# Running the first latent steps of a second attention layer inside the last iterations of the layer before it, with filler products on TensorE

## The edit

Step -1 of the second latent layer is placed by the same table behind pairs 0, 1 and 2 of iteration 17 (two slots each), so that its slots stand ahead of `out_factors`, `out_norm` and `finish` of the last batch on their engines where these come at a later pair; `run_phase` for that layer starts at step 0. The steps placed ahead get calls of `keep_busy` of their own, by a table of kind and step, where steps -4 to -2 had none; they write bank 3 in steps -3 and -2 and bank 5 in step -1. The tile `mx` is allocated with the first group of tiles, as step -1 writes it.

```diff
-         (NB, 3): ((-2, 3, SLOTS),)}
-REST = -1
+         (NB, 3): ((-2, 3, SLOTS),), (NB + 1, 0): ((-1, 0, 2),), (NB + 1, 1): ((-1, 2, 4),),
+         (NB + 1, 2): ((-1, 4, SLOTS),)}
+REST = 0
+BUSY_AHEAD = {("un_t", -3): 8, ("latent", -3): 4, ("latent_t", -3): 7, ("k", -3): 4, ("un_t", -2): 4, ("latent", -2): 4,
+              ("latent_t", -2): 4, ("un_t", -1): 3}
...
+        mx = [sb(f"mx{n}", [P, KT, MH]) for n in range(2)]
...
                     if ok(i + off):
-                        if i <= 0 and (L or i >= REST):
+                        if i < REST and not L:
+                            keep_busy(mxp[0] if i < -1 else st[0], BUSY_AHEAD.get((kind, i), 0))
+                        elif i <= 0:
                             keep_busy(st[0], BUSY_FILL.get(kind, 0) if i < -1 else BUSY_FIRST.get(kind, 0) if kind == "max_t" or i < 0 else 0)
...
-        mx = [sb(f"mx{n}", [P, KT, MH]) for n in range(2)]
```

## The computation

```python
def reference(...):
    x = L0_attn_x                                    # (16, 256, 128)
    x = x + 0.5 * _L0_ffn_ref(_layernorm(x, axis=-1), ...)   # latent attention, then experts
    x = x + _L0_attn_ref(_layernorm(x, axis=-1), ...)        # multi-query attention
    x = x + 0.5 * _L0_ffn_ref(_layernorm(x, axis=-1), ...)
    return x

def _L0_ffn_ref(x, ...):
    x = x + mla_attention(rmsnorm(x, norm1_w), Wq, Wdkv, Wuk, Wuv, Wo, ln_g, ln_b)
    x = x + moe(rmsnorm(x, norm2_w), gate_w, gate_b, W1, b1, W2, b2)
    return x

def mla_attention(x, ...):                           # 16 heads of 8, latent of 64
    q = (x @ Wq.T)...
    latent = layernorm(x @ Wdkv.T, ln_g, ln_b)
    k, v = (latent @ Wuk.T)..., (latent @ Wuv.T)...
    q, k = apply_rope(q), apply_rope(k)
    ...                                              # causal softmax(q k) v, times Wo

def _L0_attn_ref(x, ...):                            # 8 query heads of 64, one key/value head
    ...                                              # softmax(q k) v, times Wo
    return layer_norm(out, out_norm_w, out_norm_b)
```

## Baseline

| | |
|---|---|
| time, median of 3 | 1140.59 us (1136.96 to 1140.59) |
| profiled execution | 1139.48 us, span 1137.8 us |
| mean granted TensorE clock | 0.981 of full speed |
| TensorE busy | 1078.6 us, 95% of the span |
| VectorE / ScalarE / GpSimd busy | 795.4 / 681.2 / 634.6 us |
| chain that ended last, by engine | PE 69%, DVE 13%, issue 7%, ACT 4%, POOL 4%, DMA 2% |

### Its profile

The page is one execution under the profiler, slowest core; times in us unless marked ns, Lnnn a source line. Parts: engine busy times, 40 slices in busy tenths (PEclk is TensorE's granted clock), DMA queues, the critical chain, the costliest instruction groups (busy, mean ns, idle before and its releaser), DMA issues.

```text
span 1137.8 us, 28542 instructions
## 1 busy us (share of the span) xinstructions
PE 1078.6 (95%) x9513; PEld 740.0 (65%) x9513; DVE 795.4 (70%) x2362; ACT 681.2 (60%) x1893; POOL 634.6 (56%) x1206
## 2 busy tenths in 40 slices
PE   8999999999999998999999999789999999999995
PEld 4567677666557765777777776446666767655774
DVE  3778888886434436888888888377888888743443
ACT  4367776775612216888888888326777777661221
POOL 6578888885624551122222222647898888662554
PEclk9999999998999999999999999689999999999998
DMA  5443453342064622000000000132344234206461
GB/s 158 105 131 106 129 163 82 85 100 69 31 213 152 225 77 68 1 2 1 0 0 0 0 1 1 38 75 59 66 99 107 70 90 107 69 31 219 151 226 63
DMA packets 54155, 95.89 MB, mean 84 GB/s; under 512 B 5966, under 2 KB 38170, under 8 KB 54032
## 3 DMA queue, kind: packets, MB, share of 16 engines
q1 hardware_dynamic: 47120, 77.27, 25.0%
q0 software_dynamic: 6912, 17.06, 4.0%
HBM read 36.23 MB, written 25.03 MB: 54 GB/s over the span
## 4 chain that ended last, share of the span: by engine, by line
PE 69%; DVE 13%; issue 7%; ACT 4%; POOL 4%; DMA 2%; SPq 1%; ACTq 0%; DVEq 0%; POOLq 0%
PE bank L881 6%; PE bank L1294 6%; PE bank L1285 6%; PE bank L903 6%; PE bank L1713 5%; DVE mla_mx L674 5%; PE bank L869 5%; PE bank L1728 4%; PE bank L857 4%; PE bank L912 4%; PE bank L1697 3%; PE bank L794 3%; PE bank L1753 3%; ACT mqa_pr L1522 2%; PE bank L1719 2%
## 5 line engine op out<-in xcount | busy, mean ns | idle before, releaser
L509 ACT ACTIVATE mla_pr<-bank 128x512 f32<-128x512 f32 x384 | 208.3, 594 | 122.1 <-PE bank L857 121.7
L674 DVE TENSOR_REDUCE mla_mx<-bank 128x2 f32<-128x512 f32 (+1 forms) x384 | 246.6, 683 | 46.9 <-PE bank L881 43.0
L433 POOL TENSOR_SCALAR_AFFINE_SELECT mla_pr<-mla_pr 128x256 f32<-128x256 f32 (+1 forms) x384 | 179.0, 484 | 60.5 <-ACT mla_pr L509 54.5
L1522 ACT ACTIVATE mqa_pr<-bank,mqa_nmax 128x256 f32<-128x256 f32 x256 | 117.9, 482 | 0.6
L869 PE MATMUL bank<-neg,ident_bf 128*128 128x256 bf16 (+1 forms) x384 | 100.8, 314 | 15.3 <-DVE mla_mx L674 14.3
L881 PE MATMUL bank<-stack 60*128 60x256 f32 (+1 forms) x1024 | 108.2, 311 | 0.0
L1221 DVE TENSOR_SCALAR moe_h<-bank,moe_w 128x512 f32<-128x512 f32 x44 | 32.9, 748 | 99.6 <-PE bank L1285 99.6
L881 PEld LDWEIGHTS bank<-stack 60*128 60x128 f32 x1024 | 72.4, 188 | 45.0 <-issue 34.8
L1529 ACT ACTIVATE mqa_pt<-bank 128x512 f32<-128x512 f32 x128 | 78.0, 609 | 37.2 <-PE bank L1713 36.0
L903 PE MATMUL bank<-mla_pr,va 128*32 128x256 f32 (+1 forms) x2048 | 97.8, 332 | 2.6 <-POOL mla_pr L433 2.4
L857 PE MATMUL bank<-stack 62*128 62x256 f32 (+1 forms) x1024 | 92.3, 279 | 1.5 <-ACT mla_pr L509 1.5
(11 more groups left out here) (201 smaller groups left out, 2321.3 us busy)
## 6 DMA issues: line engine op xcount, KB each, us to landing
stack<-mla_parts SPq DMA_DIRECT2D x128, 256.0 KB, 4.5
moe_rows<-sorted_rows SPq DMA_DIRECT2D x20, 784.0 KB, 4.8
moe_w<-in_experts SPq DMA_DIRECT2D x22, 578.0 KB, 5.8
sorted_rows<-spare SPq DMA_DIRECT2D x8, 784.0 KB, 3.9
X<-middle SPq DMA_DIRECT2D x3, 512.0 KB, 6.2
moe_rows<-sorted_rows SPq DMA_DIRECT2D x2, 528.0 KB, 5.1
sorted_rows<-mla_rows,mla_pos POOLq DMA_INDIRECT x64, 2.7
middle<-moe_o,moe_ids POOLq DMA_INDIRECT x44, 3.7
```

The costliest lines, as they stand in the source:

```text
L433: ins = pool.affine_select(out=view, in_=view, compare_op=ALU.is_ge, fill=0.0, base=0, pattern=[[0, heads], [1, P]], channel_multiplier=-1)
L509: act.activation(pr[:, 2 * v + half, :], st[half][:, :], ACT.Exp, scale=MSCALE)\
L674: dve.tensor_reduce(mx[b % 2][:, t, half * HH + h:half * HH + h + heads], heads_of(mxp[half], v), AX.X, ALU.max, negate=True).then_inc(S.m ...
L1522: ins = act.activation(pr[:, h % PR4, t, :], sp_[p % 2][m][:, t * SEQ:(t + 1) * SEQ], ACT.Exp, bias=nmax[:, h, t:t + 1], accum_out=sums[:, ...
```

## Expected

Between 715 and 750 us a chain passing from engine to engine was taken as the bound, with TensorE at its lower clock. 5 + 2.5 - 1 gave 6.5 us less: 1134.0 us, range 1130 to 1140.

## Timing with the edit

New time over old: 0.9951, so close to no change.

The changed kernel takes 1134.71 us (median of 14, 1130.68 to 1139.19) against 1140.93 us for the kernel before (median of 14, 1135.84 to 1145.64). The ratio is 0.9951, 95% interval 0.9936 to 0.9966: 5.6 us less, 3.9 to 7.3 by the interval.

What follows compares the result with a forecast made beforehand.

Steps and rivals of the forecast that it cites:

- within half a per cent: Outcome class of the whole kernel's time: within half a per cent of the kernel before, given a chance of 0.32.
- faster: Favoured outcome class for the whole kernel's time, given a chance of 0.6.
- clock term: TensorE pieces on the chain, 718 to 750 us, about 15 us, shrink by 7 if the clock holds; 5 us counted.
- order term: Third step's row normalization on VectorE no longer stands behind the last batch's output normalization; 2.5 of 3.5 us counted.
- The filler's cost: In the first two latent steps, 35 products, 8 us against waits of some 7 us, charged at 1 us.
- What was said to follow: The pipeline behind carries the shift to the end; last output sum, 2.1 us, moves to where GpSimd has slack.
- The way to the other side: Clock falls anyway; 35 products cost 17 us against 7 us of waits; kernel near 1148 us; slower given 0.08.

## Review

### Why the prediction came out near, and which of its sizes did not

**The cause.** The changed kernel took 1134.7 us against 1140.9, 5.6 us less (3.9 to 7.3), where 1134.0 had been forecast. The gain arises in one stage, from the first latent transpose of the second latent layer to the transpose of its first row maxima: 42.18 and 44.00 us in two traces before, 36.88 and 36.90 after. Two things cause it. The third batch's normalization no longer stands behind the output normalization of the layer before, and TensorE no longer runs the stage at half clock. With the new order alone the kernel took 1138.65 us (3.2 us less, 0.9 to 5.6); with the filler products alone it took 1135.82 us (4.8 us less, 2.5 to 7.1). The drop is 0.49%, so by a hair it lies in the class of "within half a per cent", which was given 0.32, and not in the favoured one, faster, at 0.6; the interval reaches into both.

**The clock, right as a mechanism.** The forecast was that 35 products without a reader would keep TensorE at the upper of its two clock levels. There are two in these traces: by stretches of 1 us from 710 to 760 us the clock reads 1.00 or 0.50 in all eight, and values between only where it changes over. The products do keep it up: the granted clock was 0.80 from 715 to 720 us and 0.50 from 725 to 745 before, and is 1.00 from 715 to 740 after; the time at half clock in the stage fell from 27 to 3.4 us (each 5 us stretch counted as twice what its clock lacks to 1.00). The value products behind the first wait take 1.08 us, not 1.97. The median clock of whole executions says which part of the change does it: 0.980 before, 0.98 with the order alone, 0.989 with the filler alone and 0.989 with both. That products without a reader hold the clock as useful ones do rests on this: with all 35 of them it is 1.00 between 730 and 735 us in three traces (both of the changed kernel, and the filler alone), and without them 0.50 and 0.79 in the two of the kernel before and 0.50 with the order alone. What sets the clock, and how long a wait has to be for it to fall, the runs don't show.

**The size of the clock term, too large by the traces.** It was set at 5 us: 15 us of TensorE pieces on the chain of waits, all taken to run at half clock and to become fast, would save 7, of which links of GpSimd and VectorE were to take over 2. In the traces, the kernels without the filler need 11.06, 11.89 and 13.16 us from the first to the second latent transpose, and those with it, in part or in whole, 10.30 to 10.43: 0.6 to 2.9 us less. From the second to the third, where TensorE is at half clock before, the filler brings 0.75 us in either order. That makes 1.4 to 3.6 us, net of the filler's own cost, against 4 net in the forecast. Two things in the traces fit the smaller size. Of the TensorE pieces on the chain, 14.0 us between 718 and 750, some 2.8 us ran at full clock already before (722 to 724.8, and from 748.7 on), and a dip at 740.3 to 744 us keeps 3.4 us at half clock after; only some 8 us could get faster, which by the ratio 1.08 to 1.97 is 3.5 us (an estimate from these pieces). And between the second and the third transpose the chain leaves TensorE early: GpSimd's unbroken run of small operations up to the third batch's scale factors takes 7.4 us before (730.79 to 738.20) and after (729.45 to 736.81), and TensorE's clock moved only its start. So a faster TensorE waits: 2.01 us before the third transpose, and 5.32 us where only the filler is added. A kernel with the order and only the 8 products ahead of the first latent transpose shows how little the clock is worth there: its clock is low from about 722.7 to 733 us, and its stage is only 0.66 us longer than with all 35. The medians, with intervals of 2.3 us either way around 4.8, are too coarse to settle this size.

**The size of the order term, too small.** It was set at 2.5 of the 3.5 us between the scale factors and the normalization, because TensorE was thought to arrive only at 740. With the order alone, the time from the second to the third transpose fell from 15.48 us (in both traces before) to 12.38, by 3.1 us. All of it lies between the third batch's scale factors and its transpose: 4.52 us in both traces before and with the filler alone, 1.43 with the order alone. TensorE's arrival was no bound: it stood waiting for the normalization from 738.2 us on with the order alone, where the clock came back at 735, and from 736.2 with both parts. The stretch from the third transpose to the row maxima fell too, from between 15.36 and 15.64 us to 14.82, another 0.5 to 0.8. In it TensorE spent 5.5 to 5.9 us at half clock in the three traces with the old order and 3.6 with the order alone or both parts (mean clock 0.81 to 0.82, and 0.88). That may be the reason, but no run separates the two. So the order is worth 3.6 to 3.9 us in the stage. The two errors have opposite signs: 4 plus 2.5 was forecast, and 1.4 to 3.6 plus 3.6 to 3.9 found. That the sum held is in part luck.

**The filler's cost, small, but not measured by itself.** One us was charged, for 8 us of products in waits of some 7 us. The size of one product, 0.23 us at full clock and 0.49 at half, is that of the products of this form which the kernel before already has. Eight of them took 1.83 us on its chain of waits, at a clock of 1.00 (start, length, what), and three took 1.46 us on the timeline of TensorE, at 0.50:

```profile
756.69 1.83 PE bank L912 x8
```

```profile
738.85 1.46 PE L912 MATMUL bank<-neg,ident_bf 128*128 128x512 bf16 x3
```

Thus 35 make 8 us. The six longest waits of the first two latent steps add up to 5.6 us in the trace before (1.96, 0.62, 1.23, 0.73, 0.37 and 0.71), so the premise was somewhat off. That they widen with the clock up shows in two of them: the 1.23 us ahead of the first normalized latent's transpose were 1.69 with only the first wait filled, at a clock of 1.00, and the 0.37 us ahead of the second latent transpose were 0.83 in the changed kernel, beside four products of 1.03 us. But the eight products in the first wait took 1.89 of its 1.96 us, the first transpose started at 716.18 us with and without them, and the product behind it started 1.14 us later instead of 1.06. What the other products delay can't be told apart from what their clock gives. TensorE's busy time rose by 3.9 us, from 1078.6 to 1082.5 (and from 1068.2 to 1072.1 in the second pair of traces), far less than the 8 us of 35 products, as the real work got faster meanwhile (eight value products in 1.08 us in place of 1.97).

**What was said to follow, right.** The shift passes down the pipeline: the maxima of batch 1 come 15.46 us behind those of batch 0 before and 15.48 after, so the output sum that moved to just before the fourth step (751.72 to 754.05 us in the first trace after) delays nothing there; one operation later GpSimd is idle for 3.94 us, up to 758.97. And it reaches the end: from the first maxima to the end of the span it took 379.1 and 379.4 us in the two traces before and 379.4 in the second one after; in the first one after, two dips of the clock made it 384.4. The way to the other side, a clock that falls all the same, didn't occur: only a short dip is left, at 740 to 745 us with a clock of 0.66, in both traces of the changed kernel.

**What stays open.** How the 5.6 us divide is known only roughly: the parts by themselves add up to 8.0 us by the medians, and their intervals allow that they simply add. By the medians the filler is the larger part, by the traces of the stage the order is. Nor is the last dip explained. With 8 more products in the wait before the third latent transpose it moved to about 734 to 737 us, and the kernel took 1135.7 us, the same.

### What to carry to other kernels

When an engine runs at half clock, ask first which chain sets the pace once it is fast; the gain of a higher clock ends there, here at GpSimd's 7.4 us of work up to the scale factors. Where two layers overlap, look for work of the layer that ends standing in program order ahead of the first operations of the next: here, by the traces, moving it behind them was worth as much as the clock, or more. And compare one stage, from one fixed event to another, over two traces of each kernel, since whole spans can hide a gain of half a per cent.

### What the runs showed of the hardware that was not expected

The clock's course differed between executions of one program. Two executions of the kernel before spent the same 27 us of the same stage at half clock, but one from 718 to 721.6 and from 725 to 748.7 us, and the other, whose first latent transpose was at 711.66 us, from 711.6 to 732 and again from 739 to 745.7. Outside the stage there were dips in some executions only: at 275 to 285 us in one trace of the kernel before (0.77 and 0.55) and not in the other; at 50 to 65 us in both traces of the changed kernel:

```profile
40.00:60.00 20.00, 18.66 (x115) 11.03 (x113) 13.36 (x33) 6.32 (x15) 11.14 (x23) 0.86 0.36 95
60.00:80.00 20.00, 19.44 (x213) 12.72 (x212) 14.47 (x34) 11.34 (x26) 12.77 (x28) 0.89 0.34 96
```

Those at 50 to 65 us appeared in four of the eight traces, all four of kernels that have the new order and at least the 8 products ahead of the first latent transpose. Such a dip costs some 4.5 us, by estimate: the first latent transpose came at 711.6 us in two traces without any dip ahead of it, and at 716.2 to 716.5 in both of the changed kernel. No edit touches the program of that stretch, and why it was these four is not known. Single executions of the kernel before took from 1135.8 to 1145.6 us, and longer ones tend to have a lower mean clock: 1145.53 us at 0.974, 1136.14 us at 0.987.
